# A graph network's third attention layer: the residual x through memory copies and an accumulating store, and one idle product a block on TensorE

## What was changed

Each of the first two GAT layers copies part of x to `x2` from memory to memory on SyncE's queue, one copy a batch behind the store of its table: four of seven blocks in the first layer, three in the second. The third layer no longer loads x nor multiplies it by the identity. Its sum is stored by GpSimd with a DMA that adds to what stands in `x2`. A bf16 product of 512 columns of ones into a PSUM buffer that nobody reads follows each block's bias product. SyncE's loads of own rows now wait for the averages themselves, since the store no longer stands before them on its queue. Semaphore counts of the store ring are carried on to the dot-product layer.

```diff
+COPIED = (0, G0), (G0, BATCH)
 def gat_layer(...):
+            def copy_x(a, last=False):
+                if last:
...
+                else:
+                    v, w = (t[bass.ds(a.i * (BATCH * P), BATCH * P), :].rearrange("(b p) f -> b (p f)", p=P) for t in (x_copy, x))
+                    sp.dma_start(v[lo:hi, :], w[lo:hi, :]).then_inc(x_copied, 16)
...
                 store(a)
+                copy_x(a, after == 0)
             over_batches(sp, first, batch)
+            sp.wait_ge(x_copied, 16 * (NBATCH + (hi == BATCH)))
+WARM = 1
 def last_gat_layer(...):
+        p_warm = s.ps("p_warm", [P, 512])
+        warm = k.ones_b[:].unsqueeze(1).to_broadcast([P, 4, P])
         # gpsimd
+            def store(a):
+                pool.wait_ge(averaged, (a.i + 1) * BATCH + AHEAD)
+                pool.sem_inc(passed, 1)
+                pool.dma_start(x_out[bass.ds(a.i * (BATCH * P), BATCH * P), :].rearrange("(b p) f -> p b f", p=P),
+                               x_rows[:, a.s], accum_op=ALU.add).then_inc(stored[a.s], 16)
+            def batch(a, after):
+                if after >= RG:
+                    gather(a.plus(RG))
+                store(a)
         # sync
-                for h in range(2):
-                    load_x(Batch(0, h))
             def batch(a, after):
-                if after >= 2:
-                    load_x(a.plus(2), after == 2)
-                store(a)
                 if after >= RG:
+                    sp.wait_ge(averaged, (a.i + 1) * BATCH + AHEAD)
                     load_own(a.plus(RG))
         # vector, average
+                if b == 0:
+                    dve.wait_ge(stored[a.s], a.round * 16)
         # tensor, add_up
-                if b == 0:
-                    pe.wait_ge(x_loaded[a.s], (a.round + 1) * 32)
-                nc.tensor.matmul(sums(a, b)[:, 0:F], k.ident[:], x_rows[:, a.s, b, :],
-                                 start=False, stop=False, skip_group_check=True)
                 nc.tensor.matmul(sums(a, b)[:, 0:F], k.ones_b[0:3, :], k.b2_parts[:],
                                  start=False, stop=True, skip_group_check=True).then_inc(summed, 1)
+                for j in range(WARM):
+                    nc.tensor.matmul(p_warm[:], k.ones_b[:], warm[:], start=True, stop=True)
```

More of the change, by code:

```diff
@@ L112, in __init__ @@
         self.out_dma = [s.sem(f"out_dma{i}") for i in range(RING_OUT)]
+        self.out_count = [0] * RING_OUT
         self.crowded = s.sb("crowded", [P, 1], I32)
@@ L1048, in copy, with gat_layer @@
                             self.p_turn[:, 0:n * P]).then_inc(self.copied, 1)
-def gat_layer(nc, k, graph, table_in, layer, table_out):
+COPIED = (0, G0), (G0, BATCH)
+def gat_layer(nc, k, graph, table_in, layer, table_out, x, x_copy):
     with ExitStack() as ctx:
@@ L1074, in gat_layer @@
         stored = [s.sem(f"stored{i}") for i in range(2)]
+        x_copied = s.sem("x_copied")
         block = ctx.enter_context(nc.Block())
@@ L1112, in store @@
                              out_rows[:, a.q]).then_inc(stored[a.q], 16)
+            lo, hi = COPIED[layer]
+            def copy_x(a, last=False):
+                if last:
+                    n0 = (NBATCH - 1) * BATCH * P
+                    lo_row, hi_row = n0 + lo * P, min(n0 + hi * P, N)
+                    sp.dma_start(x_copy[lo_row:hi_row, :], x[lo_row:hi_row, :]).then_inc(x_copied, 16)
+                    if hi == BATCH:
+                        sp.dma_start(x_copy[N:NP, :], x[0:NP - N, :]).then_inc(x_copied, 16)
+                else:
+                    v, w = (t[bass.ds(a.i * (BATCH * P), BATCH * P), :].rearrange("(b p) f -> b (p f)", p=P) for t in (x_copy, x))
+                    sp.dma_start(v[lo:hi, :], w[lo:hi, :]).then_inc(x_copied, 16)
             def first():
@@ L1387, with last_gat_layer @@
 SUMS = 4
-def last_gat_layer(nc, k, graph, table_in, x, x_out):
+WARM = 1
+def last_gat_layer(nc, k, graph, table_in, x_out):
     with ExitStack() as ctx:
@@ L1408, in last_gat_layer @@
         loaded = [s.sem(f"loaded{i}") for i in range(RG)]
-        x_loaded = [s.sem(f"x_loaded{i}") for i in range(RG)]
-        stored = [s.sem(f"stored{i}") for i in range(RG)]
+        stored = k.out_dma
         block = ctx.enter_context(nc.Block())
@@ L1430, in gather, with first @@
                                             bounds_check=N - 1, oob_is_err=False).then_inc(gathered[a.s], 16)
-            with pool.Fori(0, turns) as turn:
-                for h in range(RG):
-                    gather(Batch(turn, h))
+            def store(a):
[3 more added lines that the diff above has]
+                               x_rows[:, a.s], accum_op=ALU.add).then_inc(stored[a.s], 16)
+            def first():
+                for h in range(RG):
+                    gather(Batch(0, h))
+            def batch(a, after):
+                if after >= RG:
+                    gather(a.plus(RG))
+                store(a)
+            over_batches(pool, first, batch)
             for h in range(RG):
                 k.pool_count[h] += turns * 16 * BATCH
+                pool.wait_ge(stored[h], turns * 16)
+                k.out_count[h] += turns * 16
         @block.sync
@@ L1443, in load_own @@
                              ).then_inc(loaded[a.s], 16)
[L1445 to L1452, removed]
             def first():
@@ L1470, in _ @@
             over_batches(sp, first, batch)
-            for h in range(RG):
-                sp.wait_ge(stored[h], 16 * turns)
         @block.vector
@@ L1980, in dot_layer @@
         q_loaded = [s.sem(f"q_loaded{i}") for i in range(2)]
-        stored = k.out_dma
+        stored, stored_before = k.out_dma, k.out_count
         block = ctx.enter_context(nc.Block())
@@ L2028, in _ @@
                 k.pool_count[h] += turns * 16 * BATCH
-                pool.wait_ge(stored[h], turns * 32)
+                pool.wait_ge(stored[h], turns * 32 + stored_before[h])
         @block.sync
@@ L2281, in finish @@
                 if b == 0:
-                    act.wait_ge(stored[a.s], a.round * 32)
+                    act.wait_ge(stored[a.s], a.round * 32 + stored_before[a.s])
                 nc.scalar.copy(out_rows[:, a.s, b, :], p_next[:, 0:F]).then_inc(row_done, 1)
@@ L2662, in gnn_kernel @@
         with nc.If(crowded == FITS):
-            gat_layer(nc, k, by_dst, tables[0], 0, tables[1])
-            gat_layer(nc, k, by_dst, tables[1], 1, tables[0])
-            last_gat_layer(nc, k, by_dst, tables[0], x, x2)
+            gat_layer(nc, k, by_dst, tables[0], 0, tables[1], x, x2)
+            gat_layer(nc, k, by_dst, tables[1], 1, tables[0], x, x2)
+            last_gat_layer(nc, k, by_dst, tables[0], x2)
         if_fit, k.pool_count = k.pool_count, dealt
```

## What the kernel has to compute

```python
h = jnp.maximum(_layernorm(x), 0.0)
x = x + _L0_gnn_ref(h, src, dst, W, al, ar, b)      # three GAT layers, no activation after the third
h = jnp.maximum(_layernorm(x), 0.0)
x = x + _L1_gnn_ref(h, src, dst, Wq, bq, Wk, bk, Wv, bv, Wo, bo)   # dot-product attention
# one GAT layer:
h = (x @ W).reshape(N_NODES, HEADS, HEAD_DIM)
e = leaky_relu(el[src] + er[dst], 0.2)
a = exp(e - m[dst]) / s[dst]                        # softmax over the edges that end in a node
out = segment_sum(h[src] * a[:, :, None], dst) + b
```

## Baseline

| what | value |
|---|---|
| median of 3 runs | 5252.12 us (5248.73 to 5253.5) |
| the profiled execution's own time | 5240.44 us |
| its span in the trace | 5238.8 us |
| TensorE busy | 4876.1 us (93%) |
| VectorE busy | 4676.3 us (89%) |
| GpSimd busy | 2105.4 us (40%) |
| mean granted TensorE clock | 0.976 |
| first and second GAT layer | about 850 to 2357 us |
| third GAT layer | about 2364 to 3150 us |

### Profiler output for the unedited kernel

How to read it: one execution, slowest core, us unless ns; L and a number is a source line. 1 busy time by engine, 2 the same in 40 slices (tenths; PEclk the granted TensorE clock), 3 DMA queues, 4 the chain that set the end, 5 groups by cost and what they waited for, 6 DMA issues and landing times. The chain is left out here.

```text
span 5238.8 us, 107088 instructions
## 1 busy us (share of the span) xinstructions
PE 4876.1 (93%) x23802; PEld 3584.3 (68%) x23802; DVE 4676.3 (89%) x14090; ACT 2112.3 (40%) x7228; POOL 2105.4 (40%) x1778
## 2 busy tenths in 40 slices
PE   4999799999989999997899897999999988999998
PEld 3777577777767777775666664555555556888887
DVE  7998699999979999997888886888888878999998
ACT  2565355555545555551111112333333323444443
POOL 0001344444444444426555541122112116777774
PEclk9999899999989999998999998999999998999999
DMA  4666454545445545437777775767677758999997
GB/s 134 204 219 209 132 159 155 161 155 159 147 130 163 157 155 163 154 124 225 239 239 241 239 215 188 230 226 233 223 236 231 228 204 226 248 242 246 241 246 158
DMA packets 928150, 1032.31 MB, mean 197 GB/s; under 512 B 78344, under 2 KB 845184, under 8 KB 928008
## 3 DMA queue, kind: packets, MB, share of 16 engines
q1 hardware_dynamic: 787448, 846.49, 49.9%
q0 software_dynamic: 140560, 184.23, 15.5%
HBM read 691.90 MB, written 469.55 MB: 222 GB/s over the span
## 5 line engine op out<-in xcount | busy, mean ns | idle before, releaser
L1092 POOL DMA_INDIRECT kept_rows<-table,gat_place x784 | 813.7, 1038 | 932.8 <-DVE gat_mean L1174 631.0
L1929 PE MATMUL qkv_product<-w_qkv,qkv_hidden_t 128*128 128x256 f32 (+1 forms) x3136 | 1079.8, 487 | 19.3 <-DVE qkv_rows L1819 18.3
L1289 PE MATMUL gat_p_next<-kept_w_gat,gat_mean_t 128*128 128x280 f32 x3136 | 880.9, 403 | 0.0
L1929 PEld LDWEIGHTS qkv_product<-w_qkv,qkv_hidden_t 128*128 128x128 f32 x3136 | 566.4, 191 | 254.3 <-issue 190.9
L1289 PEld LDWEIGHTS gat_p_next<-kept_w_gat,gat_mean_t 128*128 128x128 f32 x3136 | 577.5, 190 | 151.4 <-DVE gat_mean_t L1181 41.1
L1768 POOL TENSOR_TENSOR kept_rows<-qkv_xin,b_o_row 128x1792 f32<-128x1792 f32 x56 | 224.3, 4006 | 937.1 <-DMA out<-kept_rows 873.6
L1428 POOL DMA_INDIRECT kept_rows<-table,gat_place x392 | 427.0, 1089 | 377.9 <-DVE gat_x_rows L1514 176.0
L1997 POOL DMA_INDIRECT kept_rows<-kv_table,dot_place x392 | 448.4, 1144 | 248.9 <-DVE dot_mean L2105 107.6
L1354 ACT COPY gat_out_rows<-gat_p_next 128x264 f32<-128x264 f32 x784 | 297.4, 379 | 602.4 <-PE gat_p_next L1289 602.4
L1271 PE MATMUL gat_p_sum<-kept_rows,gat_onehot 128*128 128x264 f32 x1568 | 504.3, 404 | 20.5 <-DVE kept_rows L1158 3.1
L1345 ACT ACTIVATE gat_mean_t<-gat_p_mean,kept_b_col 128x128 f32<-128x128 f32 x1568 | 496.0, 372 | 52.1 <-PE gat_p_mean L1280 45.8
(11 more groups left out here) (261 smaller groups left out, 9966.1 us busy)
## 6 DMA issues: line engine op xcount, KB each, us to landing
kept_rows<-table SPq DMA_DIRECT2D x168, 896.0 KB, 5.1
table<-gat_out_rows SPq DMA_DIRECT2D x112, 924.0 KB, 4.3
kv_table<-qkv_rows SPq DMA_DIRECT2D x56, 1792.0 KB, 9.5
table<-order_rows_out SPq DMA_DIRECT2D x56, 924.0 KB, 4.2
q_table<-qkv_rows SPq DMA_DIRECT2D x56, 924.0 KB, 4.3
kept_er<-q_table SPq DMA_DIRECT2D x56, 924.0 KB
x<-gat_x_rows SPq DMA_DIRECT2D x56, 896.0 KB, 5.0
dot_own_v<-kv_table SPq DMA_DIRECT2D x56, 896.0 KB, 9.3
```

The source lines that it names most:

```text
L1092: pool.indirect_dma_start(rows[:, a.s, b, 0, :], None, table_in, bass.IndirectOffsetOnAxis(place[:, a.s, b:b + 1], 0), bounds_check=N - 1, ...
L1289: last = nc.tensor.matmul(p_next[q][:, 0:WCOLS], mean_t[:, ring(a, b), c, :], k.w_gat[:, layer + 1, c, :], start=(c == 0), stop=(c == 1))
L1929: last = nc.tensor.matmul(product[m][out][:, 0:cols], hidden_t[:, r, c, :], w[:, c, :], start=(c == 0), stop=(c == 1))
```

## Expected

The prediction took TensorE and VectorE in lockstep to bound the third layer, with VectorE the limit after the change. From 5252 us, 55 off the stage and 10 added at layer ends gave 5207 us, range 5170 to 5246.

## On the chip

The edit cost 1.3% of the run time.

The change made the kernel slower: 5317.13 us median of four runs (5298.19 to 5327.64) against 5250.42 us before, a ratio of 1.0126 with a 95% interval of 1.011 to 1.0142. The range and the direction were both missed. The profiled execution took 5298.19 us (span 5296.6 us), against 5240.44 us before, and it is the lowest of the four. The mean granted clock of TensorE is lower in the slower runs: 0.948 at 5298.19 us, 0.945 at 5311.96, 0.941 at 5322.3 and 0.943 at 5327.64, against 0.976 before.

A forecast was written before the change was run, and what follows sets the result against it.

The forecast's parts named there:

- TensorE sheds 0.25 us a block, so VectorE becomes the limit at 12.5 us a batch: Third layer: TensorE sheds 1.75 us a batch; VectorE, with 11.9 us of work a batch, becomes the limit.
- The size with the clock held: Third layer: a batch was to take 12.5 us, making the stage 55 us shorter over 56 batches.
- GpSimd just fits: Third layer: an accumulating store of 1.6 to 2.0 us fits GpSimd's 3.3 us a batch of waiting for VectorE.
- The copies hardly change the first two layers' bodies: First two layers: copies ride where DMA is half busy (0.51) and TensorE 99%, so bodies hardly change.
- The layer ends cost about 10 us: Two layer ends: waiting for a last copy and a slower last store adds about 10 us.
- The way to the other side: GpSimd's descriptors and accumulating traffic limit the third layer at 13.5 us a batch or over; near 5285 us; slower given 0.09.

## Review

### Why the prediction was wrong

The main cause is TensorE's granted clock in the third layer. The change took an f32 product of 256 columns a block off TensorE and put one idle bf16 product of 512 columns in its place. With that, the granted clock fell from 0.99 to 0.79 in the layer's 700 steady us, swinging between 2.4 GHz and 1.2 GHz. A batch took 12.75 us at the one and 17.99 us at the other, the layer 800.3 us instead of 757.4, and the kernel 5317 us instead of 5250. Four more runs show that it was the clock, and that the memory side was not the cause. With two idle products a block instead of one, the clock stayed at 1.00 and the kernel took 5238.45 us. With none it was 0.51, at 5382.09 us. With only the product swapped in the kernel before, without copies or accumulating store, the clock was 0.81 and the time 5285.52 us, against 5248.82 for the kernel before in the same set. With the copies and the accumulating store kept, but an idle f32 product of the old size in place of the bf16 one, the clock was 1.00 and the time 5253.44 us.

- **"TensorE sheds 0.25 us a block, so VectorE becomes the limit at 12.5 us a batch."** This is the step that failed. It took TensorE's durations as fixed, while they grow 1.7 to 1.8 times when the clock drops to its lower level: the idle product's slot, estimated at 0.35 us, measured 0.23 us at the full clock and 0.40 us at the lower one, and the two passes of the one-hot product went from 0.61 to 1.09 us. So with less work, TensorE became the limit at the lower level, in 42% of the steady 700 us by the mean clock. At the full clock the step held: in 20 us there VectorE was busy 94% and TensorE 86%. The rows of before gave a hint, a granted clock of 0.98 in this layer, where a long stretch of the first layer had 1.00. The forecast did not ask what would happen with less work there, though the change's own idle product raised that question.
- **The size with the clock held.** 55 us were claimed for the stage, from a batch of 12.5 us instead of 13.5 (56 batches at 1.0 us make 56). With the one idle product forecast, a batch at the full clock took 12.75 us, which for 56 batches would be some 42 us by an estimate. With two idle products and the clock at 1.00, the stage gained 21.3 us (757.4 to 736.1). VectorE's work there was close to the forecast 11.9 us a batch, 638.96 us for 53 batches or 12.1. But the batch took 13.2 us. VectorE still waited 1.15 us a batch, 0.6 us of it for TensorE's transposes before the reciprocal (0.95 us before the change), and the second idle product takes back part of what was shed.
- **"GpSimd just fits."** Right. The accumulating store took 1.77 us of GpSimd a batch, between the 1.6 and 2.0 us read from the other layer, and its gathers still waited 150.8 us for VectorE. With two idle products, where batches follow each other every 13.2 us, they still waited 78.8 us in 53 batches. At 12.5 us a batch no run shows it.
- **"The copies hardly change the first two layers' bodies."** Right. In 400 us of the first layer TensorE did 395.74 us of work, against 395.75, while the DMA share rose from 0.51 to 0.61. In 350 us of the second it did 346.55, against 346.67, while the share rose from 0.47 to 0.56.
- **"The layer ends cost about 10 us."** About right: the third layer began 3.5 us later and the stage behind it began 7.5 us later after the last sum, 11.0 us together. With an idle f32 product like the one taken out, all else of the change kept, the kernel took 5253.44 us against 5248.82, and the interval reaches from 1 us less to 9 us more. So the memory side of the change costs no more than that, net of the 7.4 us by which the third layer was shorter there (750.0 us against 757.4).
- **The way to the other side.** The forecast named GpSimd's descriptors and the accumulating traffic as what could make it slower, with 5285 us. Slower it was, but through another mechanism, which no sentence of the forecast held: with only the product swapped, and neither copies nor accumulating store, the third layer was 37.9 us longer, of the 42.9 us that the whole change cost it.

What TensorE did before the clock fell can be read from the changed kernel's waits in 2420 to 2440 us, where the clock was 0.83 and then 0.95, ahead of the stretch at 0.50 (engine, line, what it waited for, total, times, longest):

```profile
PEld gat_p_sum L1622 <- DVE gat_x_rows L1539: 4.3, 4, 1.4
...
PE gat_p_sum L1622 <- DVE kept_rows L1523: 3.1, 4, 1.1
```

TensorE waited for VectorE several times, never for longer than 1.4 us, and no such wait in the 700 steady us was longer. The Trainium skill, "TensorE: Matmul & The Clock Gate", section "HAM oscillation — how this bites in real kernels", describes such a swing and lays it to long waits for data between bursts of products. The trace agrees on the swing, 0.50 and 1.00 in turn, and does not agree on the long wait.

The length of a single wait does not tell when the clock falls either. With two idle products a block TensorE waited for VectorE up to 1.3 us at a time, and the clock stayed at 1.00 over the 700 steady us:

```profile
PEld gat_p_sum L1622 <- DVE gat_x_rows L1539: 108.1, 101, 1.3
```

That the swap of the products lowered the clock is shown. What in TensorE's work the granted clock follows stays open.

### What to carry to other kernels

Before taking work off TensorE, look at its granted clock in that stage. Where it is just under full, less work can lower the clock and make every remaining product slower, so durations read at the full clock do not sum. An idle product is a cure only at a size that is measured: here two a block held the clock at 1.00 and gained 10 us against the kernel before, one left it at 0.79 and lost 67 us, none left it at 0.51 and lost 133 us. The sign that an experiment got it right is the granted clock in the row of that stage, not TensorE's busy share, which was 91%, 92% and 98% in the three: products that take longer keep it busy longer.

### What the runs showed of the hardware

- The clock swings within a stage that does the same work every batch. At 0.50, TensorE had no idle time at all (20.00 of 20 us), the clock came back to 1.00, TensorE then waited for VectorE again (17.14 of 20 us busy), and the clock fell again. In the 70 stretches of 10 us from 2420 to 3120 us, 14 had a mean clock of 0.55 or less and 17 of 0.99 or more with one idle product. With two idle products, all 70 were at 0.99 or more. A TensorE that the profile shows as busy does not bring the clock back by itself: with no idle product it was busy 687.64 of 700 us, and 65 of the 70 stretches were at 0.55 or less.
- One idle bf16 product of 512 columns takes a slot of 0.23 us at the full clock and 0.40 us at the lower one, by the starts of the instructions around it. The Trainium skill, "TensorE: Matmul & The Clock Gate", section "Wait — 56ns, not 53.3ns?", gives 215.7 and 426.7 ns from start to start for this size at the two levels, which the trace bears out to within 0.03 us.
- In the kernel with two idle products, an accumulating store of 896 KB landed 8.9 us after its issue by GpSimd (median). The plain store on SyncE's queue took 5.0 us in the kernel before, but 7.9 us with only the product swapped in that kernel, so not all of the difference need come from the adding.
